# Two attention layers over 16 images: own instruction orders for the first and last steps, work handed to GpSimd and ScalarE, and double buffers

**Profile.** One profiled execution on the slowest core, in us unless ns is written; L12 is line 12 of the kernel. 1 busy time (PEld: TensorE's weight loads), 2 busy tenths in 40 slices (PEclk: granted clock), 3 DMA queues, 4 the chain that ended last, 5 costly groups with the idle time before them and its releaser, 6 DMA issues.

```text
span 378.4 us, 13215 instructions
## 1 busy us (share of the span) xinstructions
PE 318.7 (84%) x4922; PEld 225.2 (60%) x4922; DVE 317.2 (84%) x1133; ACT 268.6 (71%) x795; POOL 60.3 (16%) x55
## 2 busy tenths in 40 slices
PE   1447678899999999999999998989898999887755
PEld 1235455566666666666666676766666666564432
DVE  2865558999999999999999999999999999986550
ACT  1022344969696969697978879796969696948671
POOL 1202030303021121212121212120303030101000
PEclk9986688999999999999999999999999999969996
DMA  7333150504041322323141415050505050414200
GB/s 257 56 79 126 37 145 16 140 5 131 26 143 30 98 73 88 84 72 100 57 114 43 129 28 144 16 156 17 153 7 166 3 159 13 126 42 125 58 15 16
DMA packets 27811, 31.14 MB, mean 82 GB/s; under 512 B 7650, under 2 KB 23012, under 8 KB 27364
## 3 DMA queue, kind: packets, MB, share of 16 engines
q1 hardware_dynamic: 27168, 29.89, 27.6%
q10 hardware_dynamic: 580, 0.40, 0.4%
HBM read 21.89 MB, written 8.64 MB: 81 GB/s over the span
## 4 chain that ended last, share of the span: by engine, by line
PE 63%; DVE 14%; ACT 10%; issue 8%; DMA 2%; SPq 1%; ACTq 1%; POOL 1%; DVEq 0%; POOLq 0%
PE ps_t L893 11%; PE ps_m L964 8%; PE ps_s L878 7%; PE ps_s L848 6%; PE ps_s L913 5%; ACT p L410 5%; PE ps_s L860 5%; PE ps_m L939 5%; DVE s L618 3%; PE ps_m L906 3%; ACT p1t L394 3%; PE ps_m L945 2%; PE ps_m L972 2%; PE ps_m L834 2%; DMA w0o_sb<-in_w0o 1%
## 5 line engine op out<-in xcount | busy, mean ns | idle before, releaser
L410 ACT ACTIVATE p<-s,nmax 128x256 f32<-128x256 f32 x256 | 127.9, 510 | 0.1
L618 DVE CUSTOM_DVE_ANT_0 s<-ps_s,bias 128x256 f32<-128x256 f32 x256 | 96.5, 420 | 10.0 <-PE ps_s L848 5.9
L893 PE MATMUL ps_t<-consts_sb,p 128*128 128x128 f32 x512 | 82.6, 285 | 12.4 <-ACT p1t L394 6.9
L893 PEld LDWEIGHTS ps_t<-consts_sb,p 128*128 128x128 f32 x512 | 57.5, 145 | 33.8 <-issue 28.6
L848 PE MATMUL ps_s<-k1s,q1s 128*128 128x256 bf16 x256 | 44.5, 278 | 10.6 <-DVE nmax L618 9.2
L394 ACT COPY p1t<-ps_t 128x512 f32<-128x512 f32 x80 | 46.4, 580 | 9.7 <-PE ps_t L893 9.4
L410 ACT ACTIVATION_READ_ACCUMULATOR p<-s,nmax 128x1 f32 x256 | 51.0, 199 | 0.0
L348 POOL TENSOR_TENSOR k0m<-k,consts_sb 128x1024 f32<-128x1024 f32 x16 | 30.3, 1893 | 81.2 <-ACT k L440 81.2
L427 ACT COPY v<-ps_m 32x256 f32<-32x256 f32 x64 | 23.2, 363 | 27.4 <-PE ps_m L906 26.8
L362 POOL TENSOR_TENSOR parts<-rest,parts 128x512 bf16<-128x512 f32 x16 | 18.6, 1162 | 129.8 <-DVE parts L705 129.8
L631 DVE COPY p1t<-ps_t 128x512 f32<-128x512 f32 x48 | 33.0, 688 | 4.3 <-PE ps_t L893 4.3
(11 more groups left out here) (87 smaller groups left out, 520.4 us busy)
## 6 DMA issues: line engine op xcount, KB each, us to landing
parts_dram<-parts SPq DMA_DIRECT2D x48, 128.0 KB, 1.8
k1s<-parts_dram SPq DMA_DIRECT2D x48, 128.0 KB, 2.9
q1s<-parts_dram SPq DMA_DIRECT2D x32, 192.0 KB, 3.3
q1s<-parts_dram SPq DMA_DIRECT2D x16, 128.0 KB, 2.3
k1s<-parts_dram SPq DMA_DIRECT2D x32, 64.0 KB, 3.0
out<-out_all SPq DMA_DIRECT2D x16, 128.0 KB, 1.9
x_all<-in_x SPq DMA_DIRECT2D x1, 1024.0 KB, 8.0
bias_nat<-strips SPq DMA_DIRECT2D x4, 256.0 KB
```

What stands on the lines that cost most here:

```text
L410: last = nc.scalar.activation(p1[:, g % PB, j, :], s1[:, g % SB, j, :], ACT.Exp, scale=-1.0, bias=nmax1[:, g, j:j + 1], accum_out=sum1[:, ...
L618: last = nc.vector.tensor_tensor_reduce(out=s1[:, g % SB, j, :], in0=ps_s1[:, g % 2, j * TOK:(j + 1) * TOK], in1=bias[:, half, J1 * rg + j ...
L893: last = nc.tensor.transpose(ps_t1[:, at:at + P], p1[:, g % PB, j, k * P:(k + 1) * P], ident)
```

**Starting point.**

| | before |
|---|---|
| median of 3 runs | 378.22 us (377.99 to 379.59) |
| profiled execution, its own time | 380.16 us |
| its span in the trace | 378.4 us |
| TensorE busy | 318.7 us, 84% |
| VectorE busy | 317.2 us, 84% |
| ScalarE busy | 268.6 us, 71% |
| GpSimd busy | 60.3 us, 16% |
| mean granted TensorE clock | 0.954 |

**Computes.**

```python
def _gn(v, G=32, eps=1e-05):
    g = v.reshape(B_, H_, W_, G, C_ // G)
    m = jnp.mean(g, axis=(1, 2, 4), keepdims=True)
    s = jnp.var(g, axis=(1, 2, 4), keepdims=True)
    return ((g - m) / jnp.sqrt(s + eps)).reshape(v.shape)

# layer 0, in windows of 64 tokens
qkv = xw @ w_qkv.T + b_qkv
scores = jnp.einsum('bhqd,bhkd->bhqk', q, k) * scale
scores = jnp.where(mask[None, :, None], scores, NEG_INF)
out = jnp.einsum('bhqk,bhkd->bhqd', jax.nn.softmax(scores, axis=-1), v)
out = out @ w_out.T + b_out

# layer 1, 256 tokens
qkv = jnp.einsum('bhwc,cf->bhwf', x, w_qkv)
scores = jnp.einsum('bqhd,bkhd->bhqk', q, k) * scale + pos_bias[None]
out = jnp.einsum('bhqk,bkhd->bqhd', jax.nn.softmax(scores, axis=-1), v)
out = jnp.einsum('bhwf,fo->bhwo', out.reshape(B, H, W, heads * kd), w_out)

x = x + _L0_conv_ref(_gn(x), ...)
x = x + _L1_conv_ref(_gn(x), ...)
```

**Modification.**

- The common order of all steps is replaced. Each engine has a list of its own for the first eight or nine steps and for the last ones, and a common `step(t)` in a new order for those between, t from 8 or 9 to 15.
- Layer 0's v: ScalarE (VectorE for images 0, 1 and 4) makes one copy of `ps_m0` to `v0_next` in place of four copies by 32 partitions, and GpSimd spreads it over `v0` with a product with a 0/1 constant.
- GpSimd also takes layer 0's normalisation and the middle part's cast from VectorE. VectorE copies the row sums `rsum1_rows`, which ScalarE did, and ScalarE copies six of eight turned groups, where it copied five.
- Group statistics of layer 0 come in three chunks: image 0, images 1 to 3 (both VectorE), and images 4 to 15. For the last, ScalarE accumulates sums and squares, and GpSimd computes the roots.
- The seed of the root is one operation (two before); maximum and sum over the big window are one reduction over two axes in place of a reduction and a second operation.
- The position bias is loaded ahead of `w1o`. Layer 0's weights have a semaphore of their own. The first projection waits for these alone.
- `q1s`, `k1s`, `v1` and both `xn` hold two images, taken in turn.
- A few TensorE products whose result nobody reads (`keep_warm`) stand in the first and last steps.

```diff
-OFFSETS = 7
-CHUNKS = [(0, 1), (1, IMG)]
+
+CHUNKS = [(0, 1), (1, 4), (4, IMG)]
+LATE = len(CHUNKS) - 1
+TURNED = 2
...
+        v0_next = sb("v0_next", [P, BLOCKS, NG, D0])
...
-        q1s = sb("q1s", [P, H1, TOK], BF16)
-        k1s = sb("k1s", [P, H1, TOK], BF16)
+        q1s = sb("q1s", [P, 2, H1, TOK], BF16)
+        k1s = sb("k1s", [P, 2, H1, TOK], BF16)
         v1_next = sb("v1_next", [P, TOK])
-        v1 = sb("v1", [P, QH, H1, SLOT])
+        v1 = sb("v1", [P, 2, QH, H1, SLOT])
...
+            def normalise0(n):
+                wait_shift0(pool, n)
+                if n[0] >= TURNED:
+                    pool.wait_ge(v0_done, n[1] - TURNED)
+                nc.gpsimd.tensor_scalar(xn[0][:, n[0] % 2], image(x_all, n[0]), column(root[0][:, 3], n[0]), column(shift0, n[0]), ALU.mult, ALU.add).then_inc(xn_done[0], 1)
...
+            def middle_part(n):
+                pool.wait_ge(rest_done, n[1])
+                if later(n):
+                    pool.wait_ge(stacked, n[0] * STACKED)
+                nc.gpsimd.tensor_copy(parts[:, 1], rest[:]).then_inc(part_done[1], 1)
+
+            def place_v0(n):
+                pool.wait_ge(v0_out, n[1])
+                if later(n):
+                    pool.wait_ge(pv0_done, n[0])
+
+                nc.gpsimd.tensor_tensor(v0[:].rearrange("p b g j d -> p (b g) j d"),
+                                        v0_next[:].rearrange("p b g d -> p (b g) d").unsqueeze(2).to_broadcast([P, BLOCKS * NG, J0, D0]),
+                                        own_head.unsqueeze(1).unsqueeze(3).to_broadcast([P, BLOCKS * NG, J0, D0]), ALU.mult).then_inc(v0_kept, 1)
...
+            def late_roots0():
+
+                cols = slice(*CHUNKS[LATE])
+                n = cols.stop - cols.start
+                pool.wait_ge(late_var_out_done, 1)
+                nc.gpsimd.tensor_scalar(late_eps[:, cols], late_sums[:, 1, cols], EPS, None, ALU.add).then_inc(late_step, 1)
+                pool.wait_ge(late_step, 3)
+                nc.gpsimd.tensor_tensor(ve[0][:, :, cols], late_eps[:, cols].unsqueeze(1).to_broadcast([P, 4, n]),
+                                        rsqrt_scales.unsqueeze(2).to_broadcast([P, 4, n]), ALU.mult).then_inc(late_step, 1)
+                pool.wait_ge(late_step, 4)
+                nc.gpsimd.tensor_scalar(root[0][:, 0, cols].bitcast(I32), ve[0][:, 3, cols].bitcast(I32), -0.5, float(RSQRT_SEED),
+                                        ALU.mult, ALU.add).then_inc(late_step, 1)
+                for k in range(3):
+                    z = root[0][:, k, cols]
+                    pool.wait_ge(late_step, 5 + 4 * k)
+                    nc.gpsimd.tensor_tensor(square0[:, k, cols], z, z, ALU.mult).then_inc(late_step, 1)
+                    pool.wait_ge(late_step, 6 + 4 * k)
+                    nc.gpsimd.tensor_tensor(resid[0][:, k, cols], square0[:, k, cols], ve[0][:, k, cols], ALU.mult).then_inc(late_step, 1)
+                    pool.wait_ge(late_step, 7 + 4 * k)
+                    nc.gpsimd.tensor_scalar(late_resid3[:, k, cols], resid[0][:, k, cols], -1.0, 3.0, ALU.mult, ALU.add).then_inc(late_step, 1)
+                    pool.wait_ge(late_step, 8 + 4 * k)
+                    nc.gpsimd.tensor_tensor(root[0][:, k + 1, cols], late_resid3[:, k, cols], z, ALU.mult).then_inc(late_step, 1)
+                nc.gpsimd.tensor_scalar(late_minus_mean[:, cols], late_sums[:, 0, cols], -1.0, None, ALU.mult).then_inc(late_step, 1)
+                pool.wait_ge(late_step, 18)
+                nc.gpsimd.tensor_tensor(shift0[:, cols], late_minus_mean[:, cols], root[0][:, 3, cols], ALU.mult).then_inc(late_shift0_done, 1)
+
             def last_part(n):
...
+            def step(t):
+                widen_sums1(at(t - 6))
+                place_v0(at(t - 3))
+                middle_part(at(t - 4))
+                normalise0(at(t - 2))
+                last_part(at(t - 4))
+                mask_k0(at(t - 2))
...
+            def late_sums0(imgs):
+
+
+                for n, to in enumerate(LOADS):
+                    act.wait_ge(x_loaded[n], 16)
+                for img in imgs:
+                    last = nc.scalar.activation(image(out_all, img), image(x_all, img), ACT.Identity, scale=1.0 / (SIDE * TOK), accum_out=column(sums16, img))
+                last.then_inc(sums16_done, 1)
+
+            def late_squares0(imgs, count):
+
+                act.wait_ge(sums16_done, count)
+                for img in imgs:
+                    last = nc.scalar.activation(image(x1_all, img), image(x_all, img), ACT.Square, scale=-1.0 / SIDE, bias=column(sums16, img), accum_out=mv[0][:, img, 1:2])
+                last.then_inc(late_squares_done, 1)
+
...
             def keep_v0(n):
                 act.wait_ge(v0_done, n[1])
                 if later(n):
-                    act.wait_ge(pv0_done, n[0])
-                blocks = ps_m0[:, 0:TOK].rearrange("p (b g d) -> p b g d", b=BLOCKS, g=NG)
-                for j in range(J0):
-                    r = slice(UNIT * j, UNIT * (j + 1))
-                    last = nc.scalar.copy(v0[r, :, :, j, :], blocks[r])
-                last.then_inc(v0_kept, 1)
...
+            def step(t):
+                keep_p1t(at(t - 6), 0)
+                keep_q0(at(t - 3))
+                exp1(at(t - 6), 2)
+                keep_p1t(at(t - 6), 1)
+                exp1(at(t - 6), 3)
+                keep_k0(at(t - 3))
+                exp1(at(t - 6), 4)
+                keep_p1t(at(t - 6), 3)
+                exp1(at(t - 6), 5)
+                exp1(at(t - 6), 6)
+                keep_p1t(at(t - 6), 5)
+                exp1(at(t - 6), 7)
+                keep_p1t(at(t - 6), 6)
+                keep_v0(at(t - 3))
+                keep_p1t(at(t - 6), 7)
+                place_v1(at(t - 6))
+                keep_v1(at(t - 5))
+                first_part(at(t - 4))
+                exp0(at(t - 3))
+                exp1(at(t - 5), 0)
+                exp1(at(t - 5), 1)
+                keep_p0t(at(t - 3))
...
+            keep_q0(at(0))
+            keep_k0(at(0))
+            late_sums0(range(4, 10))
+            late_sums0(range(10, 16))
+            exp0(at(0))
+            keep_p0t(at(0))
+            keep_q0(at(1))
+            keep_k0(at(1))
+            late_squares0(range(4, 10), 1)
+            late_squares0(range(10, 16), 2)
+            exp0(at(1))
+            late_mean_out()
+            keep_p0t(at(1))
+            first_part(at(0))
+            keep_q0(at(2))
+            keep_k0(at(2))
+            order_keys(act, nc.scalar.copy, 0)
+            late_var_out()
...
+            def one_column_norm0():
+
+
+                chunk_stats0(0)
+                dve.wait_ge(mean_summed[0], 1)
+                nc.vector.tensor_copy(mean0[:, 0:1], ps_gn0[:, 0, 0, 0:1]).then_inc(mean0_done, 1)
+                dve.wait_ge(mean0_done, 1)
+                nc.vector.tensor_scalar(dev0[:, 0:1], mv[0][:, 0, 0:1], mean0[:, 0:1], None, ALU.subtract).then_inc(dev0_done, 1)
+                dve.wait_ge(dev0_done, 1)
+                nc.vector.tensor_scalar(var[0][:, 0:1], dev0[:, 0:1], dev0[:, 0:1], mv[0][:, 0, 1:2], ALU.mult, ALU.add).then_inc(var_done[0], 1)
+                dve.wait_ge(var_summed[0], 1)
+                nc.vector.scalar_tensor_tensor(ve[0][:, :, 0:1], ps_gn0[:, 0, 1, 0:1].unsqueeze(1).to_broadcast([P, 4, 1]), EPS,
+                                               rsqrt_scales.unsqueeze(2), ALU.add, ALU.mult).then_inc(ve_done[0], 1)
+                dve.wait_ge(ve_done[0], 1)
+
+                nc.vector.tensor_scalar(root[0][:, 0, 0:1].bitcast(I32), ve[0][:, 3, 0:1].bitcast(I32), -0.5, float(RSQRT_SEED - (1 << 31)),
+                                        ALU.mult, ALU.add).then_inc(root_done[0][0], 1)
+                for k in range(3):
+                    z = root[0][:, k, 0:1]
+                    dve.wait_ge(root_done[0][k], 1)
+                    nc.vector.tensor_scalar(resid[0][:, k, 0:1], z, z, ve[0][:, k, 0:1], ALU.mult, ALU.mult).then_inc(resid_done[0][k], 1)
+                    dve.wait_ge(resid_done[0][k], 1)
+                    nc.vector.tensor_scalar(root[0][:, k + 1, 0:1], resid[0][:, k, 0:1], 3.0, z, ALU.subtract, ALU.mult).then_inc(root_done[0][k + 1], 1)
+                dve.wait_ge(root_done[0][3], 1)
+                nc.vector.tensor_scalar(shift0[:, 0:1], mean0[:, 0:1], -1.0, root[0][:, 3, 0:1], ALU.mult, ALU.mult).then_inc(shift0_done, 1)
+
+            def small_weights():
...
-                nc.vector.tensor_reduce(max0[:], ps_s0[:, 0:COLS0].rearrange("p (r k) -> p r k", k=UNIT), AX_X, ALU.max).then_inc(max0_done, 1)
...
+                big, small = rows_of_pieces(ps_s0)
+                nc.vector.tensor_reduce(max0[:, 0:KB * J0].rearrange("p (q j) -> p q j", q=KB), big, AX_XY, ALU.max)
+                nc.vector.tensor_reduce(max0[:, KB * J0:], small, AX_X, ALU.max).then_inc(max0_done, 1)
...
+            def keep_rows1(n):
+                dve.wait_ge(rows1_turned, n[1])
+                if later(n):
```

(233 more changed lines are left out.)

1354 lines of the change are left out of this document (951 added, 403 removed).

**Forecast.** The prediction took TensorE and VectorE together to bound the middle, with TensorE idling outside it. From 378.2 us it took 7 for the middle, 9 for the start and 6 for the end: 356 us, range 345 to 367 us.

**After the run.** Run time went down by 8.4%.

| | before | after |
|---|---|---|
| median | 378.9 us, 4 runs (377.99 to 381.37) | 347.88 us, 4 runs (346.13 to 348.33) |
| span of the profiled execution | 378.4 us | 345.9 us |
| ratio after to before | | 0.9162, 95% interval 0.9122 to 0.9202 |

A forecast was written before the change was run, and what follows sets the result against it.

The forecast's parts named there:

- That TensorE and VectorE bound the middle together: From 70 to 320 us, both engines were taken as the bound: TensorE busy 235.9 of 250 us, VectorE 236.7.
- That TensorE's work stays, so the middle can gain at most its idle 14.1 us: From 70 to 320 us, unchanged TensorE work capped the gain at 14.1 us idle; half, 7 us, was expected.
- VectorE's relief: Per image, moving normalisation, a cast and a turned copy off VectorE was to save 1.2 us net of about 19.
- The start, 9 us: First 70 us: earlier first projection, late statistics off VectorE and overlapping images were to win 9 of 29.2 us idle.
- The end, 6 us: Last 58.4 us: projecting image 15's keys earlier was to mostly hide 4.03 us of DMA and seven issues: 6 us.
- The way to end slower, GpSimd's longer chains: At every image, GpSimd's results reach TensorE late; 1.5 us waits per image would give 380 us; slower had chance 0.04.

**Why the direction and the time came out, and the middle and the end were sized wrong.**

The kernel went from 378.9 to 347.9 us, where 356 us was forecast with a range of 345 to 367. It is faster mainly because an image's period in the middle fell from 19.76 to 18.04 us: 22.5 of the 32.5 us by the traces. That came from the new order with its second buffers and the new division of work together, and from neither half alone. With nearly the old division of work in the new order the kernel took 367.9 us, and in its repeated steps an image took 19.85 us or more. With nearly the new division in the old order, GpSimd's normalisation in a slow form, it took 396.8 us, the period 20.75. With the second buffers alone it took 378.7 us, the period 19.76.

- **That TensorE and VectorE bound the middle together.** Half wrong. A cast of 0.42 us more per image on VectorE, which was 95% busy, made the old kernel 0.2% slower, within the measurement's uncertainty; 0.43 us more on TensorE made it 1.1% slower. The old order was paced by TensorE and what it waited for. VectorE was close behind. In the new order its work counts: with two operations of 0.40 and 0.42 us put back on it, for the later images alone, the kernel took 360.1 us in place of 347.9, the period grew by 1.1 us, and TensorE waited 2.7 us in 40 for VectorE's copies, against 0.4. Whether VectorE bounds the kernel after as it stands, at 94% busy, wasn't tested by added work.
- **That TensorE's work stays, so the middle can gain at most its idle 14.1 us, of which half was expected, 7 us.** This is the step that failed. The middle gained 22.5 us, more than the stated maximum. The idle time gave 8.4 us, near the expected half. The other 14.1 us came out of TensorE's busy time for the same products, 241.5 us before and 227.5 after, which the sum had put at no change. A turned group is counted 0.60 us or more, but where the next group's data are ready that group starts 0.44 us after it; in a stretch where it had to wait, 0.72 us went by with 0.06 us shown as idle. Busy time thus held waits that an order could remove. The weight loads, 13.3 us an image, didn't move.
- **VectorE's relief, estimated at 1.2 us an image, as the source of the middle's gain.** It measured 1.7 us (18.7 to 17.0), and its worth depends on the order. Moving the normalisation and the cast to GpSimd in the old order changed nothing (379.6 us, ratio 0.9996, 0.9975 to 1.0017). In the new order the move is worth 11 to 12 us.
- **The start, 9 us.** The size was near: 7.7 us. The kernel with the old division in its repeated steps kept this gain (image 2's addition at 65.57 us, 65.28 after, 72.97 before), so it belongs to the first steps' own lists and operations. Which of these gave how much wasn't separated.
- **The end, 6 us from hiding the DMA that brings image 15's stacked keys.** The DMA left the chain, but from image 15's addition to the end only 2.3 us were saved, 48.5 to 46.2 us. The step that failed is taking this piece of the chain, 7.3 us with its issues, as idle time to be won. Beside it TensorE was turning image 14's groups, which has to be done anyway: it was busy 4.1 us and idle 3.2, and waited only 0.9 us for the DMA itself. What TensorE waited for most in this stage is the copies of turned groups out of the one bank of `ps_t1`, 8.4 us before and 9.3 after. What a second bank would give wasn't tested.
- **The way to end slower, GpSimd's longer chains.** It didn't come about: GpSimd's busy share rose from 16% to 33%, and TensorE waited once in the whole execution for its normalisations, 3.5 us, not among the waits from 180 to 220 us. A slow form of one GpSimd operation did cost 0.8% in the old order.

That the total came within 8.1 us is partly luck, because the wrong sizes were of opposite sign: the middle was 15.5 us too small, the start and the end together 5.0 us too large (by the traces, which differ by 32.5 us where the medians differ by 31.0).

What stays open: the order and the second buffers can't be fully parted. The new order with single buffers for the stacked q and k and for layer 1's v took 417.6 us, its TensorE waiting for the stacking DMA at each image, but its list also has a store behind each stacking, which the old one has ahead. And of the 20 us that the division of work is worth in the new order, 11 to 12 belong to the two VectorE operations; in the rest, from v, the row sums and the turned copies, 3 us go with two falls of the granted clock, and part may be the places in which these operations were put back.

**What to carry to other kernels.**

Don't take TensorE's idle time as the most that a better order can give: look at the start-to-start time of the same groups where their data are ready, and compare it with the stretch at hand. Don't take the length of a DMA on the chain as the gain from hiding it: look at what TensorE does meanwhile. Before valuing an operation taken off an engine, add one of the same size to it and see whether the time moves: here, with VectorE about 95% busy in both kernels, 0.42 us more cost 0.09 us an image in the old order, and 0.82 us put back cost 1.1 us in the new one. Order, buffers and division of work are to be changed and judged together where each engine runs a fixed list. Here the second buffers alone, the new division alone, and the new order with the old division in its repeated steps each left the middle within 3 us of what it was, or made it longer, and together they took 22.5 us off it.

**What the runs showed of the hardware.**

GpSimd's `tensor_scalar` with two operands from columns, 128x256 float32, took 1.22 us as subtract-and-multiply and 0.56 us as multiply-and-add. VectorE took 0.40 us for the first form. The cast of 128x512 from float32 to bfloat16 took 0.61 us on GpSimd and 0.42 us on VectorE.
